# Self attention: query squares by way of products with the identity, the phases written out, and the first step's projections between the tiles of the norm

## The chip, the core and the metric

The kernel runs as one program on 1 core of one Trainium2 chip. The metric is the device time of one execution in microseconds (us); lower is better.

## The reference, cut to what matters

The program computes two decoder layers on x (4 x 256 tokens, 512 features). The change lies in the first of six sublayers, self attention of layer 0, which has 32 heads of 128 dims:

```python
def rmsnorm(x, w):
    var = jnp.mean(xf * xf, axis=-1, keepdims=True)
    return (w * (xf * jax.lax.rsqrt(var + EPS))).astype(x.dtype)
q = (hidden_states @ Wq + bq).reshape(b, n, H, HD)
k = (hidden_states @ Wk + bk).reshape(b, n, H, HD)
v = (hidden_states @ Wv + bv).reshape(b, n, H, HD)
q = rmsnorm(q, gq)
k = rmsnorm(k, gk)
scores = jnp.einsum('bnhd,bmhd->bhnm', q, k) * scale
attn = jax.nn.softmax(scores.astype(jnp.float32), axis=-1).astype(q.dtype)
out = jnp.einsum('bhnm,bmhd->bnhd', attn, v).reshape(b, n, H * HD)
return out @ Wo + bo
...
x = x + _L0_attn_ref(_layernorm(x, axis=-1), L0_attn_Wq, ...)
```

## The kernel before

All sublayers work on one residual tensor `core.x` in SBUF. Nearly every matrix product is made in three passes of fp32r operands: each operand is split into a rounded part `hi` (written by ScalarE) and the rest `lo` (written by VectorE or GpSimd), and `product` (L105 to L109) adds hi x lo, lo x hi and hi x hi in PSUM.

`self_attention` first normalises x with `Norm` in eight tiles of 128 tokens: VectorE takes the statistics, GpSimd makes scale and shift, ScalarE writes the normed tile, TensorE turns it, ScalarE and VectorE write `hT.hi` and `hT.lo`. GpSimd then adds the output bias `bo` to x. On ScalarE and VectorE the first weights are split between tiles 2 to 5 (`first_w`). `bo` lies in the buffer `raw_o`, which later takes the raw output weights, so SyncE loads those only when all eight biases are added.

Then come 32 steps (16 groups of 2 heads, each in 2 halves of 512 tokens). They are pipelined by hand over phases: each engine has a list `phase(new, cur, old)` of the operations of three steps in a fixed order, and `phases` runs it for n = 0 to 33, phases 3 to 26 as a hardware loop (`Fori`) of six rounds of four phases. The lists are followed literally: an engine that waits for one operation holds all behind it. A step projects keys and values in four token chunks (`keys_values`, bank of `proj`), projects the queries of two heads in transposed form (`queries`, 128 dims x 512 tokens), turns the normed keys (`turn_keys`), and makes eight units of scores, exponents, turned probabilities (`turn_probs`) and two-unit sums over values (`weigh`), and four output products (`output`). The turned things share two PSUM banks, `core.turn`, in the order of the table `TURN_USES`; `turn_ready` and `turn_free` count their uses.

The query's mean square needs a sum over partitions. Before: ScalarE squares the projection from PSUM (`square_queries`, L729) into `sq_q`, then makes `qT.hi` (L735); TensorE multiplies each 128 x 128 piece of `sq_q` as weights with one column of ones (`query_sums`, L865, F32 operands); VectorE scales the 128 x 4 result (`query_means`, L568) and GpSimd takes the power (L448).

Of the kernel before, what the change touches and what calls it, by code (L numbers as in the profile page):

```python
# [28 lines left out]
P = 128  # L29
# [82 lines left out]
class Norm:  # L112
# [22 lines left out]
    def vector(self, dve, after=lambda i: None):  # L135
        c, n0 = self.c, self.n0

        def statistics(i):
            dve.bn_stats(c.stats[:, i, :], c.x[:, i, :]).then_inc(self.stats_ready, 1)  # L139
            dve.wait_ge(self.stats_ready, n0 + i + 1)  # L140
            dve.bn_aggr(c.mv[:, i, :], c.stats[:, i, :]).then_inc(self.mean_ready, 1)

        def lo(i):
            dve.wait_ge(self.hi_ready, n0 + i + 1)
            chunk = self.columns(i)
            dve.tensor_tensor(self.pair.lo[:, :, chunk], c.turn[i % 2][:].rearrange("p (k t) -> p k t", k=KC),  # L146
                              self.pair.hi[:, :, chunk].bitcast(F32), ALU.subtract).then_inc(self.hT_ready, 1)

        AHEAD = 3
        for i in range(TC + AHEAD):  # L150
            if i < TC:
                statistics(i)
            if i >= AHEAD:
                lo(i - AHEAD)
                after(i - AHEAD)

    def gpsimd(self, pool):
        c, n0 = self.c, self.n0
        for i in range(TC):
            pool.wait_ge(self.mean_ready, n0 + i + 1)  # L160
            pool.tensor_scalar(c.shift[:, i:i + 1], c.mv[:, i, 0:1], -1.0, None, ALU.mult)
            pool.tensor_scalar(c.vareps[:, i:i + 1], c.mv[:, i, 1:2], LN_EPS, None, ALU.add)\
                .then_inc(self.var_eps_ready, 1)
            pool.wait_ge(self.var_eps_ready, n0 + i + 1)
            pool.tensor_tensor(c.rstd[:, i:i + 1], c.vareps[:, i:i + 1], c.neg_half[:, 0:1], ALU.pow)\
                .then_inc(self.rstd_ready, 1)
            pool.wait_ge(self.rstd_ready, n0 + i + 1)
            pool.tensor_tensor(c.shift[:, i:i + 1], c.shift[:, i:i + 1], c.rstd[:, i:i + 1], ALU.mult)\
                .then_inc(self.shift_ready, 1)
        if self.bias is not None:  # L170
            pool.wait_ge(self.bias_loaded, 16)
            for i in range(TC):
                pool.wait_ge(self.h_ready, n0 + i + 1)
                pool.tensor_tensor(c.x[:, i, :], c.x[:, i, :], self.bias, ALU.add).then_inc(c.bias_added, 1)

    def tensor(self, pe, after=lambda i: None):
        c, n0 = self.c, self.n0
        for i in range(TC):
            pe.wait_ge(self.h_ready, n0 + i + 1)
            if i >= 2:  # L180
                pe.wait_ge(self.hT_ready, n0 + i - 1)
            for k in range(KC):
                last = pe.transpose(c.turn[i % 2][:, k * P:(k + 1) * P], c.h[:, i % 2, k * P:(k + 1) * P],  # L183
                                    c.ident[:])
            last.then_inc(self.turned, 1)
            after(i)

    def scalar(self, act, after=lambda i: None):

        c, n0 = self.c, self.n0  # L190
        for i in range(TC + 1):
            if i < TC:
                act.wait_ge(self.shift_ready, n0 + i + 1)
                if i >= 2:
                    act.wait_ge(self.turned, n0 + i - 1)
# [9 lines left out]
def self_attention(nc, core, io, name, eps):  # L205
# [17 lines left out]
    O_PIECE = D // 2  # L223
    O_PIECES = 2 * HPG
    BIASES = 16 * (1 + 2 * HPG)
    LOOP = (3, 27)

# [2770 lines left out]
```

## Time and profile before

| what | value |
|---|---|
| median of 3 runs | 2459.5 us (2458.68 to 2459.65) |
| the profiled execution, its own time | 2456.37 us |
| its span in the trace | 2454.2 us |
| mean granted TensorE clock | 0.967 |
| PE busy | 2301.1 us (94%) |
| VectorE (DVE) / ScalarE (ACT) / GpSimd (POOL) busy | 1400.6 / 1167.4 / 1118.1 us |

The table gives whole-program sums. The self attention's steps occupy TensorE from about 27 us to about 1095 us of the span; what an engine's share means there has to be read from that stretch alone.

### The profile page before, as it was taken

To read this page: it belongs to the slowest core of one execution; us is meant where nothing else is said; L and a number is where in the kernel's file an instruction comes from. 1 tells how busy PE (TensorE), PEld (TensorE's weight loads), DVE (VectorE), ACT (ScalarE), POOL (GpSimd) and SP (SyncE) were. 2 spreads that over 40 slices of the span, in tenths; PEclk is the share of its full clock that TensorE was granted. 3 is DMA by queue.
4 is the path that set the end of the run, shared out by engine and by line. 5 is a ranking of instruction groups with operands and counts; after the bars stand their busy time and mean duration, and the time that the engine had idled before them with its cause. 6 is when DMAs were issued, how large, how long until landed. Compare 5 with 4: busy or idle time off the path is not lost. (4 is left out here: it accounts for less than half of the span.)

```text
span 2454.2 us, 40647 instructions
## 1 busy us (share of the span) xinstructions
PE 2301.1 (94%) x13576; PEld 1938.5 (79%) x13576; DVE 1400.6 (57%) x3273; ACT 1167.4 (48%) x2793; POOL 1118.1 (46%) x1464
## 2 busy tenths in 40 slices
PE   5999999999999999988999999889989879999977
PEld 4888888888888888866888888768868867888856
DVE  3565665555555665655666666642246445666644
ACT  4555555555555555545454445320024435556531
POOL 5555455555555555434344333132146235446432
PEclk9999999999999999998999999989989879999988
DMA  3111111111001111002111110021024021000010
GB/s 104 35 38 38 37 37 37 37 37 37 28 15 35 37 37 35 12 30 92 44 44 43 43 43 17 1 86 38 14 79 111 2 67 28 16 17 14 1 31 35
DMA packets 88573, 93.81 MB, mean 38 GB/s; under 512 B 17760, under 2 KB 64992, under 8 KB 88416
## 3 DMA queue, kind: packets, MB, share of 16 engines
q1 hardware_dynamic: 88416, 91.99, 12.1%
q8 instruction: 66, 1.08, 0.2%
q14 instruction: 91, 0.75, 0.1%
HBM read 85.68 MB, written 6.29 MB: 37 GB/s over the span
## 5 line engine op out<-in xcount | busy, mean ns | idle before, releaser
L441 POOL TENSOR_TENSOR self_probs<-self_probs,self_rsum 128x256 f32<-128x256 f32 x256 | 157.1, 614 | 305.6 <-DVE self_rsum L589 305.6
L107 PE MATMUL quad<-self_w_lo,self_hT_hi 128*128 128x512 f32 x512 | 218.0, 426 | 0.0
L1812 POOL TENSOR_SCALAR latent_probs<-latent_probs,latent_rsum 128x320 f32<-128x320 f32 x128 | 137.2, 1083 | 168.9 <-DVE latent_rsum L1870 168.8
L109 PE MATMUL quad<-self_w_hi,self_hT_hi 128*128 128x512 f32 x512 | 202.6, 396 | 0.0
L108 PE MATMUL quad<-self_w_hi,self_hT_lo 128*128 128x512 f32 x512 | 200.8, 392 | 0.0
L758 ACT CAST self_probsT_hi<-turns 128x256 fp32r<-128x256 f32 x256 | 95.5, 373 | 153.8 <-PE turns L889 142.0
L749 ACT ACTIVATE self_probs<-quad,self_nmax,self_rms_q 128x256 f32<-128x256 f32 x256 | 145.9, 570 | 4.4 <-DVE self_nmax L582 4.2
L574 DVE TENSOR_REDUCE self_top<-quad 128x1 f32<-128x256 f32 x256 | 106.7, 417 | 38.5 <-PE quad L109 38.0
L456 POOL TENSOR_TENSOR self_w_lo<-self_raw,self_w_hi 128x384 fp32r<-128x384 f32 x120 | 120.0, 1010 | 2.1 <-ACT self_w_hi L698 2.1
L596 DVE TENSOR_TENSOR self_probsT_lo<-turns,self_probsT_hi 128x256 fp32r<-128x256 f32 x256 | 106.3, 415 | 24.7 <-ACT self_probsT_hi L758 24.0
L1968 ACT ACTIVATE latent_probs<-quad,latent_nmax 128x320 f32<-128x320 f32 x128 | 66.3, 523 | 102.6 <-DVE latent_nmax L1865 102.6
L107 PE MATMUL quad<-self_hT_lo,self_w_hi 128*128 128x512 f32 x256 | 107.0, 418 | 8.1 <-DVE self_v_lo L538 8.1
L109 PEld LDWEIGHTS quad<-self_w_hi,self_hT_hi 128*128 128x128 f32 x512 | 96.3, 188 | 22.7
L742 ACT ACTIVATE self_kT_hi<-turns,self_gain 128x256 fp32r<-128x256 f32 x128 | 60.9, 476 | 102.3 <-PE turns L855 102.3
L532 DVE TENSOR_TENSOR self_tok<-quad,self_bias_k 128x256 f32<-128x256 f32 x128 | 54.1, 422 | 97.2 <-ACT self_v_hi L712 97.2
L107 PE MATMUL quad<-self_wo_lo,self_outT_hi 128*128 128x512 f32 x256 | 107.5, 420 | 1.5 <-DVE self_outT_lo L605 1.4
L108 PEld LDWEIGHTS quad<-self_w_hi,self_hT_lo 128*128 128x128 f32 x512 | 97.2, 190 | 12.0
L107 PE MATMUL quad<-context_wq_lo,context_hT_hi 128*128 128x512 f32 x256 | 106.5, 416 | 0.0
L107 PEld LDWEIGHTS quad<-self_w_lo,self_hT_hi 128*128 128x128 f32 x512 | 96.8, 189 | 11.6
L1284 DVE TENSOR_REDUCE context_ss<-context_sq 128x4 f32<-128x512 f32 x64 | 43.9, 686 | 104.6 <-ACT context_sq L1400 104.4
L422 POOL TENSOR_TENSOR self_ms<-self_ss,self_epsilon 128x2 f32<-128x2 f32 x128 | 24.9, 194 | 171.5 <-DVE self_ss L544 171.5
L109 PE MATMUL quad<-self_hT_hi,self_w_hi 128*128 128x512 f32 x256 | 102.0, 399 | 0.0
(361 smaller groups left out, 7683.3 us busy)
## 6 DMA issues: line engine op xcount, KB each, us to landing
self_raw<-in_L_attn_Wq_dram SPq DMA_DIRECT2D x16, 512.0 KB, 4.1
self_raw<-in_L_attn_Wk_dram SPq DMA_DIRECT2D x16, 512.0 KB, 5.1
self_raw<-in_L_attn_Wv_dram SPq DMA_DIRECT2D x16, 512.0 KB, 6.1
self_raw_o<-in_L_attn_Wo_dram SPq DMA_DIRECT2D x16, 512.0 KB, 6.7
context_raw_q<-in_L_xattn_q_dram SPq DMA_DIRECT2D x8, 1024.0 KB, 5.4
context_raw_o<-in_L_xattn_o_dram SPq DMA_DIRECT2D x8, 1024.0 KB, 5.2
experts_raw<-in_L_experts_dram SPq DMA_DIRECT2D x8, 1024.0 KB, 5.3
latent_raw<-in_L_xattn_q_dram SPq DMA_DIRECT2D x4, 768.0 KB, 4.9
```

What stands on the lines that cost most here:

```text
L107: pe.matmul(out, a_hi, b_lo, start=start, stop=False)
L108: pe.matmul(out, a_lo, b_hi, start=False, stop=False)
L109: return pe.matmul(out, a_hi, b_hi, start=False, stop=stop)
L441: pool.tensor_tensor(row, row, rsum[:, u % 4:u % 4 + 1].broadcast_to([P, SEQ]), ALU.mult)\
L456: pool.tensor_tensor(w.lo[:, 1 - st.par, k, cols], raw[:, k, cols], w.hi[:, 1 - st.par, k, cols].bitcast(F32), ALU.subtract)\
L574: dve.tensor_reduce(top[:, u % 4:u % 4 + 1], core.score[u % 2][:, 0:SEQ], AX.X, ALU.max, negate=True).then_inc(top_ready, 1)
L596: dve.tensor_tensor(probsT.lo[:, u // QC % 2, :, at], core.turn[bank][:, 0:SEQ].rearrange("p (k t) -> p k t", t=P), probsT.hi[:, u // QC % ...
L742: act.activation(kT.hi[:, st.ring, :, at_chunk(c)], core.turn[bank][:, 0:W].rearrange("p (h t) -> p h t", t=P), ACT.Copy, scale=gain[:, 0: ...
L749: act.activation(probs[:, u % 4, :], core.score[u % 2][:, 0:SEQ], ACT.Exp, bias=nmax[:, u % 4:u % 4 + 1], scale=rms_q[:, st.ring, head(u), ...
L758: act.copy(probsT.hi[:, u // QC % 2, :, at_chunk(u % QC)], core.turn[bank][:, 0:SEQ].rearrange("p (k t) -> p k t", t=P))\
L1812: pool.tensor_scalar(row, row, rsum[:, j % 2, qc:qc + 1], None, ALU.mult)\
L1968: act.activation(probs[:, j % 2 * QC + qc, :], core.score[qc][:, 0:KEYS], ACT.Exp, bias=nmax[:, j % 2, qc:qc + 1], accum_out=sums[:, j % 2 ...
```

## The change

1. The loop is gone: all phases are written out, and semaphore targets are constants. SyncE's loop too.
2. Step 0 is written out ahead of the phases, which now run from n = 1. x comes in two DMAs, the second behind the first weights; the identity has a semaphore of its own. Tiles 0 to 3 are normalised, then the weights are split, then tiles 4 to 7 are normalised between the first two key and value projections.
3. `bo` lies in `sq_q`, and the first output weights are loaded at once. GpSimd adds bo to tiles 0 to 3 before it scales tiles 4 to 7.
4. Query squares: ScalarE writes `qT.hi` from the projection, VectorE `qT.lo`; TensorE multiplies each 128 x 128 piece of lo and of hi with an fp32r identity (128 columns) into a turn bank, tokens on partitions; ScalarE squares that bank into `sq_q`; VectorE sums 128 x 4 x 128 to 128 x 4; GpSimd adds epsilon and takes the power.
5. All five lists of a phase are reordered, and `sq_k` has one buffer in place of two.

```diff
-                 ("p", 2, 1), ("k", 1, 0), ("q", 0, 0), ("p", 3, 1), ("q", 1, 0), ("p", 4, 1), ("p", 5, 1)]
+                 ("p", 2, 1), ("k", 1, 0), ("p", 3, 1), ("q", 0, 0), ("p", 4, 1), ("q", 1, 0), ("p", 5, 1)]
...
-            for n in range(LOOP[0]):
-                at(n, n % 4)
-            with engine.Fori(0, (LOOP[1] - LOOP[0]) // 4) as i:
-                for j in range(4):
-                    at(i * 4 + (LOOP[0] + j), (LOOP[0] + j) % 4)
-            for n in range(LOOP[1], STEPS + 2):
-                at(n, n % 4)
+        first = Step(0, 0)
+
+        def phases(phase):
+            for n in range(1, STEPS + 2):
+                phase(Step(n, 0), Step(n, 1), Step(n, 2))
...
+                load_x(0)
+                sp.dma_start(core.ident[:], io["ident"]).then_inc(ident_loaded, 16)
                 load_w(0)
+                load_x(1)
                 sp.dma_start(bo, io["L0_attn_bo"].partition_broadcast(P)).then_inc(bo_loaded, 16)
...
+                load_wo(0)
                 sp.wait_ge(w_ready, w_count(0))
                 load_w(1)
-                sp.wait_ge(core.bias_added, norm.biased + TC)
-                load_wo(0)
...
+                for i in range(TC):
+                    norm.scale(pool, i)
+                    if i == CHUNKS - 1:
+                        pool.wait_ge(bo_loaded, 16)
+                        for done in range(CHUNKS):
+                            norm.add_bias(pool, done)
...
-                def query_means(st, h):
-                    if st.live:
-                        n, bank = use(TURN_USES, "q", h, st)
-                        dve.wait_ge(turn_ready, n + 1)
-                        dve.tensor_scalar(ms_q[:, st.ring, h, :], core.turn[bank][:, 0:CHUNKS], 1.0 / P, eps,
-                                          ALU.mult, ALU.add).then_inc(turn_free, 1)
+                def query_squares(st, h):
+                    if st.live:
+                        dve.wait_ge(sq_q_ready, st.n * HPG + h + 1)
+                        dve.tensor_reduce(ss_q[:, h, :], sq_q[:].rearrange("p (c d) -> p c d", d=P), AX.X, ALU.add)\
+                            .then_inc(turn_free, 1)
...
                 def square_queries(st, h):
...
-                        act.activation(sq_q[:], core.proj[bank], ACT.Square, bias=bias_q[:, st.par, h:h + 1])\
+                        act.activation(sq_q[:], core.turn[bank], ACT.Square, scale=float(P) ** -0.5)\
                             .then_inc(sq_q_ready, 1)
...
-                        pe.wait_ge(sq_q_ready, st.n * HPG + (h + 1))
+                        q, _ = use(PROJ_USES, "q", h, st)
+                        pe.wait_ge(proj_free, q + 1 + RING)
                         pe.wait_ge(turn_free, n + 1)
                         for c in range(CHUNKS):
-                            last = pe.matmul(core.turn[bank][:, c:c + 1], sq_q[:, at_chunk(c)], ones[:],
-                                             start=True, stop=True)
+                            out, at = core.turn[bank][:, at_chunk(c)], at_chunk(c)
+                            pe.matmul(out, qT.lo[:, st.ring, h, at], ident_r[:], start=True, stop=False)
+                            last = pe.matmul(out, qT.hi[:, st.ring, h, at], ident_r[:], start=False, stop=True)
                         last.then_inc(turn_ready, 1)
...
+                for i in range(CHUNKS):
+                    norm.turn(pe, i)
+                for c in range(2):
+                    keys_values(first, c, 0)
+                    keys_values(first, c, 1)
+                    for i in range(2):
+                        norm.turn(pe, CHUNKS + 2 * c + i)
+                pe.wait_ge(norm.hT_ready, norm.hT_done)
+                pe.wait_ge(ident_ready, 1)
+                for h in range(HPG):
+                    queries(first, h, 0)
+                    queries(first, h, 1)
+                    turn_keys(first, h)
+                for c in range(2, CHUNKS):
+                    keys_values(first, c, 0)
+                    keys_values(first, c, 1)
+                    turn_queries(first, c - 2)
+                phases(phase)
```

How the change moves instructions, at three places. First ScalarE (ACT) from the last tiles of the norm into step 0; `self_wo_hi` are the output weights, `self_v_hi` the values out of the first projection. Before:

```order
17 L690 CAST self_w_hi<-self_raw 128x768
18 L196 ACTIVATE self_probs<-x_res,ln_shift,ln_rstd 128x512
19 L200 CAST self_hT_hi<-turns 128x4x128 x2
20 L706 CAST self_wo_hi<-self_raw_o 128x256 x2
21 L698 CAST self_w_hi<-self_raw 128x384
22 L712 CAST self_v_hi<-quad 128x256
23 L719 ACTIVATE self_sq_k<-self_tok 128x256
```

After:

```order
7 L208 CAST self_hT_hi<-turns 128x4x128 x2
8 L851 CAST self_w_hi<-self_raw 128x768 x4
9 L202 ACTIVATE self_probs<-x_res,ln_shift,ln_rstd 128x512 x2
10 L855 CAST self_ident_r<-ident 128x128
11 L745 CAST self_v_hi<-quad 128x256
12 L752 ACTIVATE self_sq_k<-self_tok 128x256
13 L208 CAST self_hT_hi<-turns 128x4x128
```

The two copies of the output weights, which wait for their DMA, no longer stand ahead of the first values, and the weights' copies stand together after the fourth tile.

Second VectorE (DVE) at the end of a steady phase; `self_hT`, `self_outT`, `self_probsT` are the split operands, L568 and L580 the work on the query's squares. Before:

```order
229 L582 TENSOR_SCALAR self_nmax<-self_top,self_rms_q 128x1
230 L596 TENSOR_TENSOR self_probsT_lo<-turns,self_probsT_hi 128x2x128
231 L531 REGISTER_ALU
232 L532 TENSOR_TENSOR self_tok<-quad,self_bias_k 128x256
233 L538 TENSOR_TENSOR self_v_lo<-quad,self_v_hi 128x256
234 L604 REGISTER_ALU
235 L605 SCALAR_TENSOR_TENSOR self_outT_lo<-outp,self_bias_v,self_outT_hi 128x256
236 L544 TENSOR_REDUCE self_ss<-self_sq_k 128x2
237 L568 TENSOR_SCALAR self_ms_q<-turns 128x4
```

After:

```order
195 L549 TENSOR_TENSOR self_v_lo<-quad,self_v_hi 128x256
196 L580 TENSOR_REDUCE self_ss_q<-self_sq_q 128x4
197 L555 TENSOR_REDUCE self_ss<-self_sq_k 128x2
198 L617 SCALAR_TENSOR_TENSOR self_outT_lo<-outp,self_bias_v,self_outT_hi 128x256
199 L608 TENSOR_TENSOR self_probsT_lo<-turns,self_probsT_hi 128x2x128
200 L542 TENSOR_TENSOR self_tok<-quad,self_bias_k 128x256
```

The reduction of the query's squares now stands ahead of the key sums, the output split and the split of the turned probabilities of unit 4.

Third TensorE (PE) around the first use for the queries in a steady phase. Before:

```order
314 L109 MATMUL quad<-self_hT_hi,self_w_hi 128x512
315 L107 MATMUL quad<-self_hT_lo,self_w_hi 128x512
316 L108 MATMUL quad<-self_hT_hi,self_w_lo 128x512
317 L109 MATMUL quad<-self_hT_hi,self_w_hi 128x512
318 L865 MATMUL turns<-self_ones,self_sq_q 128x1 x4
319 L107 MATMUL quad<-self_w_lo,self_hT_hi 128x512
```

After:

```order
366 L931 MATMUL turns<-self_ident_r,self_qT_hi 128x128
367 L930 MATMUL turns<-self_ident_r,self_qT_lo 128x128
368 L931 MATMUL turns<-self_ident_r,self_qT_hi 128x128
369 L107 MATMUL outp<-self_probsT_lo,self_v_hi 128x256
370 L108 MATMUL outp<-self_probsT_hi,self_v_lo 128x256
```

Four products with one column become eight with 128 columns (four pairs of lo and hi, of which the last stand here), and the sums over values of step n-1 follow them.

## Rows read from the trace of the kernel before

**Rows 1.** The page's part 1: busy time, share of the span and instructions.

```profile
PE 2301.1 (94%) x13576; PEld 1938.5 (79%) x13576; DVE 1400.6 (57%) x3273; ACT 1167.4 (48%) x2793; POOL 1118.1 (46%) x1464
```

**Rows 2.** Windows: stretch, its length, busy PE, PEld, DVE, ACT, POOL, clock, DMA share, GB/s.

```profile
80.00:120.00 40.00, 40.00 (x227) 34.38 (x227) 24.19 (x76) 20.98 (x60) 23.42 (x38) 1.00 0.17 53
...
880.00:960.00 80.00, 80.00 (x458) 68.88 (x456) 47.31 (x147) 44.66 (x124) 43.87 (x70) 1.00 0.09 29
```

**Rows 3.** Timeline of ACT (start us, duration us): second query square of four phases.

```profile
500.29 0.69 ACT L729 ACTIVATE self_sq_q<-quad,self_bias_q 128x512 f32<-128x512 f32 x1 [0.77 <-PE turns L865]
...
631.34 0.69 ACT L729 ACTIVATE self_sq_q<-quad,self_bias_q 128x512 f32<-128x512 f32 x1 [0.77 <-PE turns L865]
...
925.81 0.69 ACT L729 ACTIVATE self_sq_q<-quad,self_bias_q 128x512 f32<-128x512 f32 x1 [0.83 <-PE turns L865]
...
958.20 0.69 ACT L729 ACTIVATE self_sq_q<-quad,self_bias_q 128x512 f32<-128x512 f32 x1 [0.83 <-PE turns L865]
```

**Rows 4.** Timeline at the first end of a loop round, about 250 us.

```profile
249.03 0.37 ACT L758 CAST self_probsT_hi<-turns 128x256 fp32r<-128x256 f32 x1 [2.23 <-issue]
...
250.01 0.42 DVE L596 TENSOR_TENSOR self_probsT_lo<-turns,self_probsT_hi 128x256 fp32r<-128x256 f32 x1 [2.68 <-ACT self_probsT_hi L758]
...
250.68 0.38 PE L107 MATMUL outp<-self_probsT_lo,self_v_hi 128*128 128x256 f32 x1 [1.27 <-DVE self_probsT_lo L596]
```

**Rows 5.** Timeline of the start, up to the first scores.

```profile
9.76 0.69 DVE L139 BATCH_NORM_STATS2 ln_stats<-x_res 128x6 f32<-128x512 f32 x1 [9.76 <-DMA ident<-in_ident_dram]
...
17.55 0.56 ACT L200 CAST self_hT_hi<-turns 128x512 fp32r<-128x512 f32 x1
18.02 0.83 ACT L690 CAST self_w_hi<-self_raw 128x768 fp32r<-128x768 f32 x1
...
25.00 10.66 POOL L174 TENSOR_TENSOR x_res<-x_res,self_raw_o 128x512 f32<-128x512 f32 x8
...
26.72 0.78 PE L107 MATMUL quad<-self_w_lo,self_hT_hi 128*128 128x512 f32 x1
...
39.10 0.71 ACT L706 CAST self_wo_hi<-self_raw_o 128x256 fp32r<-128x256 f32 x2 [11.40 <-DMA self_raw_o<-in_L_attn_Wo_dram]
...
41.53 0.77 PE L107 MATMUL quad<-self_hT_lo,self_w_hi 128*128 128x512 f32 x1 [8.13 <-DVE self_v_lo L538]
...
56.88 0.28 PE L107 MATMUL quad<-self_kT_lo,self_qT_hi 128*128 128x256 f32 x1
```

**Rows 6.** DMA issues of the first 60 us: KB, us to landing.

```profile
x_res<-in_x_dram SPq DMA_DIRECT2D x1, 2048.0 KB, 8.2
```

**Rows 7.** Windows: DMA while x arrives (last column GB/s).

```profile
4.00:6.00 2.00, 0.00 (x0) 0.00 (x0) 0.00 (x0) 0.00 (x0) 0.00 (x0) 1.00 1.02 357
```

**Rows 8.** Timeline of PE around one call of the one-column products.

```profile
502.98 0.40 PE L109 MATMUL quad<-self_w_hi,self_hT_hi 128*128 128x512 f32 x1
503.22 0.95 PE L865 MATMUL turns<-self_ones,self_sq_q 128*128 128x1 f32 x8
504.03 0.49 PE L107 MATMUL quad<-self_w_lo,self_hT_hi 128*128 128x512 f32 x1
504.36 0.40 PE L108 MATMUL quad<-self_w_hi,self_hT_lo 128*128 128x512 f32 x1
```

**Rows 9.** Timeline of PE: fp32r products of 256 columns, the narrowest of that type.

```profile
247.50 0.28 PE L107 MATMUL quad<-self_kT_lo,self_qT_hi 128*128 128x256 f32 x1
247.62 0.28 PE L108 MATMUL quad<-self_kT_hi,self_qT_lo 128*128 128x256 f32 x1
```

**Rows 10.** Groups by line: count | busy us, mean ns of one | idle before.

```profile
L865 PE MATMUL turns<-self_ones,self_sq_q 128*128 128x1 f32 x512 | 60.6, 240 | 0.0
...
L1284 DVE TENSOR_REDUCE context_ss<-context_sq 128x4 f32<-128x512 f32 x64 | 43.9, 686 | 104.6 <-ACT context_sq L1400 104.4
```

**Rows 11.** One line, L2542 (an F32 product): ns min/median/max, first and last start.

```profile
L2542 PE MATMUL quad<-adapted_b,adapted_lowT x16: 592/598/1219, 2440.1 to 2450.4; 128*128 128x512 f32 x16
```

**Rows 12.** Timeline of DVE: the work on the query's sums.

```profile
108.44 0.16 DVE L568 TENSOR_SCALAR self_ms_q<-turns 128x4 f32<-128x4 f32 x1 [0.86 <-PE turns L865]
```

More of the change, by code:

```diff
@@ new lines, in lo, with vector @@
+    def lo(self, dve, i):
+        c, chunk = self.c, self.columns(i)
+        dve.wait_ge(self.hi_ready, self.n0 + i + 1)
+        dve.tensor_tensor(self.pair.lo[:, :, chunk], c.turn[i % 2][:].rearrange("p (k t) -> p k t", k=KC),
+                          self.pair.hi[:, :, chunk].bitcast(F32), ALU.subtract).then_inc(self.hT_ready, 1)
+    def vector(self, dve, after=lambda i: None, tiles=range(TC)):
+        AHEAD = 3
+        for n in range(len(tiles) + AHEAD):
+            if n < len(tiles):
+                self.statistics(dve, tiles[n])
+            if n >= AHEAD:
+                self.lo(dve, tiles[n - AHEAD])
+                after(tiles[n - AHEAD])
@@ L176, in tensor, with normalise @@
     def tensor(self, pe, after=lambda i: None):
+        for i in range(TC):
+            self.turn(pe, i)
+            after(i)
+    def normalise(self, act, i):
         c, n0 = self.c, self.n0
[L178 to L195, printed above, removed]
-                act.activation(c.h[:, i % 2, :], c.x[:, i, :], ACT.Identity, bias=c.shift[:, i:i + 1],
-                               scale=c.rstd[:, i:i + 1]).then_inc(self.h_ready, 1)
-            if i >= 1:
-                act.wait_ge(self.turned, n0 + i)
-                act.copy(self.pair.hi[:, :, self.columns(i - 1)],
-                         c.turn[(i - 1) % 2][:].rearrange("p (k t) -> p k t", k=KC)).then_inc(self.hi_ready, 1)
-                after(i - 1)
+        act.wait_ge(self.shift_ready, n0 + i + 1)
@@ new lines, in normalise, with hi, scalar @@
+        if i >= 2:
+            act.wait_ge(self.turned, n0 + i - 1)
+        act.activation(c.h[:, i % 2, :], c.x[:, i, :], ACT.Identity, bias=c.shift[:, i:i + 1],
+                       scale=c.rstd[:, i:i + 1]).then_inc(self.h_ready, 1)
+    def hi(self, act, i):
+        c = self.c
+        act.wait_ge(self.turned, self.n0 + i + 1)
+        act.copy(self.pair.hi[:, :, self.columns(i)],
+                 c.turn[i % 2][:].rearrange("p (k t) -> p k t", k=KC)).then_inc(self.hi_ready, 1)
+    def scalar(self, act, after=lambda i: None, tiles=range(TC)):
+        for n in range(len(tiles) + 1):
+            if n < len(tiles):
+                self.normalise(act, tiles[n])
+            if n >= 1:
+                self.hi(act, tiles[n - 1])
+                after(tiles[n - 1])
@@ L681, in _ @@
+                phases(phase)
             @block.scalar
@@ L817, in _ @@
+                for i in range(2):
+                    out_weights_hi(first, i)
+                phases(phase)
             @block.tensor
```

459 lines of the change are left out of this document (251 added, 208 removed).

## The prediction

> **What bounds the kernel now.** I read the page first, for the shares: TensorE is busy for 94% of the span, VectorE for 57%, the others for less [rows 1]. A share over six sublayers proves nothing about this one, so I next read windows inside the attention steps. There TensorE is busy for 40.00 of 40 us and 80.00 of 80 us at full granted clock, while VectorE stands at 60% and ScalarE and GpSimd lie under 60% [rows 2]. So in a steady phase only what TensorE itself must do counts; work of the others is free as long as it comes in time. Third, the length of a phase, from the same operation in neighbouring phases on the timeline. In the phases after the loop it is 958.20 - 925.81 = 32.39 us; inside the loop four phases take 631.34 - 500.29 = 131.05 us, where 4 x 32.39 would be 129.56 [rows 3]. Last, the timelines of the two places where TensorE does stand still: the loop's end [rows 4] and the start [rows 5].
>
> **Term 1, no loop: -7.5 us.** At the end of a round the first operation of ScalarE's next phase comes after 2.23 us in which it waits for nothing that the profile shows; VectorE waits for it, and TensorE's next sum over values stands 1.27 us behind VectorE [rows 4]. The period says 131.05 - 129.56 = 1.49 us a round, more than that idle time. Six rounds have five jumps back: 5 x 1.49 = 7.5. The bounds are 5 x 1.27 = 6.4, the idle time alone, and 7.5. Nothing takes the place of this stall if instructions written out arrive in time, and the phases after the loop, which are written out already, show TensorE at 80.00 of 80 [rows 2].
>
> **Term 2, the start: -9 us.** Before, statistics begin at 9.76, when x has landed; the first projection starts at 26.72 and the first scores, which open phase 1, at 56.88 [rows 5]. Between them lies an idle time of 8.13 us: ScalarE's copy of the values stands behind two copies of output weights, which waited 11.40 us for a DMA that itself waited for eight bias additions of 10.66 us in all [rows 5]. After the change `bo` has its own place and the copies stand at the end of step 0, so this wait goes.
> The new start, step by step. Half of x is 1 MB; at 357 GB/s [rows 7] that is 2.9 us less of the 8.2 us that x needed [rows 6], so statistics begin near 6.9. The third tile's `hT.hi` began 7.8 us after them (17.55), and the tiles follow 1.5 us apart, so the fourth is done at about 6.9 + 7.8 + 1.5 + 0.6 = 16.8. Four weight copies of 0.83 us [rows 5] end at 20.1, the last `w.lo` of about 1 us at 21.1: the first projection starts 5.6 us earlier. From there to the first scores it took 56.88 - 26.72 = 30.2 us, of which 8.1 idle, so 22.1 of work. Now 16 transposes of tiles 4 to 7 lie between, about 3.6 us. GpSimd first adds four biases (10.66 / 8 = 1.33 us each) and only then scales tiles 4 to 7 at 1.5 us each: with `bo` there at about 15 us, tile 4 has its scale near 22 and tile 7 near 27, and its `hT` near 33, when the queries want it. I count 1 us of waiting for that. So phase 1 starts at 21.1 + 22.1 + 3.6 + 1 = 47.8, 9.1 us earlier. I take 9. Bounds: 6 if the last tiles, the late `bo` or a low clock after the gap before the first projection cost 3 us more, 12 if nothing waits and x is there at 6.
>
> **Term 3, the squares: +3.2 us on TensorE.** Removed: per head and step four F32 products, shown as eight records (512 in all for 64 calls [rows 10]). From 503.22 to 504.03 they take 0.81 us, and the product behind them has its successor 0.33 us later where 0.23 is usual: 0.91 us a call [rows 8]. Added: eight fp32r products of 128 columns, each with a load of 128 x 128 weights. The trace has no fp32r product that narrow. The nearest row has 256 columns and stands 0.12 us before the next [rows 9]; from below, a one-column product with such a load still takes 0.81 / 8 = 0.10 us [rows 8], so that the load rather than the columns sets it. I take the nearest row, 8 x 0.12 = 0.96 us: 64 x (0.96 - 0.91) = 3.2 us. Bounds of this reading: 0 us, and 64 x 0.15 = 9.6 us if the 0.1 us behind the group is also paid.
> A rule of the Trainium skill weighs against the row here ("TensorE: Matmul & The Clock Gate", Back-to-back issue gap): it gives some 81 ns for each pair of load and product at 128 columns. By it, an estimate from that page, the eight would take 0.65 us and the term would be -17 us. The one-column rows, at 0.10 us, speak against it.
>
> **What lies beside.** VectorE gives up a scaling of 0.16 us [rows 12] and gets a reduction of 128 x 512, 0.69 us by the same shape elsewhere [rows 10]: two heads, +1.05 us in a phase of 32.4 us, from 60% to some 63%. ScalarE's square stays at 512 elements, GpSimd gets a small addition. All of this is covered by TensorE's full phase; if that cover fails it costs 1.05 us a phase (rival 2). The turn bank is now held for a square and a reduction, 0.69 + 0.69 us and handovers, some 2 us; between the two uses TensorE has six 256-column and twelve 512-column products and a turn, 0.7 + 2.8 + 0.2 = 3.7 us. The single `sq_k` buffer and the other reorderings I cost at nothing, as no engine but TensorE is over 63%.
>
> **Sum.** -7.5 - 9 + 3.2 = -13.3 us. The profiled execution took 2456.4 us (span 2454.2 and 2.2 around it), 3.1 us less than the median, 2459.5. Against its own time that is 2443.1; on the median's footing 2446.2. I forecast 2446. A measurement of this kernel can tell some 0.2% (5 us) from no change.
>
> **Rivals.**
> *1. Narrow fp32r products run like F32 ones.* An F32 product of 512 columns takes 598 ns a record [rows 11] where fp32r takes 400 [rows 8], so about 0.2 us more for 512 columns, and each F32 product makes two records [rows 10]. If a product of 128 columns were run that way, in two records at 2.4 GHz with two column times each, it would need 4 x 128 / 2.4 = 213 ns, and with two loads of 0.115 us 0.23 us. Eight take 1.84 us, so 64 x 0.93 = +60 us on the engine that sets the time: 2459.5 - 16.5 + 60 = 2503. It decides as soon as a narrow product takes over 0.147 us (0.91 / 8 = 0.115, and 16.5 us / 512 more). For it: no fp32r product under 256 columns stands anywhere in this trace, the program makes its 64-column products in F32, and a type whose wide products are quick need not be so when narrow. Against: each row of fp32r from 512 to 256 columns falls in step with the columns, 0.23 to 0.12.
> *2. VectorE's new order holds TensorE.* VectorE waits for the square before it splits the turned probabilities of unit 4, whose bank TensorE wants back for unit 5 soon after. If this comes late, the added 1.05 us stands on the path in 31 phases: +33 us, 2479. It decides from 0.43 us a phase (13.3 / 31). Against it: the 3.7 us above.
> *3. The columns set the pace.* If a 128-column product takes half of a 256-column one, 0.06 us, a call takes 0.58 us with what is behind it: 64 x -0.33 = -21 us in place of the 0 of the lower bound, 2422. That is the direction of the page's 81 ns; the one-column rows speak against it.
> *4. The loop's gain doesn't come,* because engines wait for instructions in the longer code as they did at the jump: 2446 + 7.5 = 2454. Against: the written-out phases behind the loop show no such gap.
>
> **How the numbers follow.** Forecast 0.55, with a range of its own from 2437 (12, 7.5 and 0 give 2440, less the profile's 3.1 us) to 2454 (6, 6.4 and +9.6 partly together); rival 1 0.28, rival 2 0.08, rival 3 0.04, rival 4 0.05. Slower by over 0.2% are rivals 1 and 2: 0.36. Rival 4 lies on the edge of 0.2%, so 0.03 of it count as the same. Faster is the rest, 0.61. With 0.36 on the other side, 8 in 10 needs rival 1 in the range: 2437 to 2506.
>
> **What would show it.** Right: four phases take 4 x 32.5 us without a longer one among them; the first scores come near 48 us; the identity products stand 0.12 us apart; TensorE has full windows from about 75 us on. Wrong: identity products 0.2 us or more apart and phases of 34 us or more (rival 1), idle times of TensorE before turned probabilities that end with VectorE (rival 2), waits for the last tiles of the norm at 25 to 40 us over 3 us.

## The result and the profile after

The changed kernel takes **2441.9 us** (median of 4, 2439.84 to 2442.43) against 2459.1 us (median of 4, 2457.28 to 2459.65) before: ratio 0.993, 95% interval 0.9914 to 0.9945, so 17.2 us less, where 13.3 were forecast. Its profiled execution took 2441.75 us, of which the span is 2440.0, at a mean clock of 0.966. That is 14.6 us under the profiled execution of before, which lay 2.7 us under its own median. The account below is made trace against trace.

The page's part 1 answers to [rows 1]: VectorE works 49 us more, TensorE 3 us less.

```profile
PE 2298.2 (94%) x13576; PEld 1937.1 (79%) x13576; DVE 1449.8 (59%) x3273; ACT 1179.4 (48%) x2794; POOL 1130.5 (46%) x1527
```

**A steady phase.** First windows of the changed kernel (stretch, its length, busy PE, PEld, DVE, ACT, POOL, clock, DMA), of which the first answers to [rows 2]; the others are the end of the self attention.

```profile
880.00:960.00 80.00, 80.00 (x457) 68.78 (x455) 52.22 (x150) 44.90 (x124) 46.61 (x78) 1.00 0.09 29
...
1050.00:1060.00 10.00, 7.93 (x49) 6.54 (x49) 6.56 (x22) 4.81 (x16) 2.14 (x4) 1.00 0.00 0
1060.00:1070.00 10.00, 8.25 (x31) 6.65 (x32) 4.39 (x14) 2.97 (x11) 2.12 (x4) 0.66 0.01 2
1070.00:1080.00 10.00, 7.02 (x29) 5.03 (x27) 3.56 (x9) 2.24 (x6) 0.61 (x1) 0.83 0.00 0
```

Then ScalarE's timeline (start, duration): the first query square of three phases in a row, for [rows 3].

```profile
910.17 0.60 ACT L763 ACTIVATE self_sq_q<-turns 128x512 f32<-128x512 f32 x1 [0.47 <-PE turns L931]
...
942.47 0.60 ACT L763 ACTIVATE self_sq_q<-turns 128x512 f32<-128x512 f32 x1 [0.47 <-PE turns L931]
...
974.76 0.60 ACT L763 ACTIVATE self_sq_q<-turns 128x512 f32<-128x512 f32 x1 [0.47 <-PE turns L931]
```

TensorE is still without a gap, and a phase takes 32.30 and 32.29 us (32.29 in the median of all) where it took 32.39. This is the sign that I had wrong: I expected each phase to grow by 0.1 us. Of the 31 periods only one is over 0.1 us longer than the others. So 31 x 0.09 = 2.8 us are saved, and the long round ends of [rows 3] are gone.

One call of the identity products, on TensorE's timeline; it answers to [rows 8].

```profile
520.95 0.40 PE L109 MATMUL quad<-self_w_hi,self_hT_hi 128*128 128x512 f32 x1
521.18 0.23 PE L930 MATMUL turns<-self_ident_r,self_qT_lo 128*128 128x128 f32 x1
521.24 0.27 PE L931 MATMUL turns<-self_ident_r,self_qT_hi 128*128 128x128 f32 x1
521.35 0.28 PE L930 MATMUL turns<-self_ident_r,self_qT_lo 128*128 128x128 f32 x1
...
521.91 0.27 PE L931 MATMUL turns<-self_ident_r,self_qT_hi 128*128 128x128 f32 x1
522.03 0.33 PE L107 MATMUL outp<-self_probsT_lo,self_v_hi 128*128 128x256 f32 x1
522.19 0.28 PE L108 MATMUL outp<-self_probsT_hi,self_v_lo 128*128 128x256 f32 x1
```

Read the starts, not the durations: products overlap. From the first to the product behind the group are 0.85 us for eight; that product's successor comes 0.16 us later where 0.12 is usual for 256 columns, so a call costs 0.89 us. The one-column call cost 0.91.

**The start**, from several engines' timelines, for [rows 5].

```profile
6.55 0.69 DVE L137 BATCH_NORM_STATS2 ln_stats<-x_res 128x6 f32<-128x512 f32 x1 [6.55 <-DMA x_res<-in_x_dram]
...
14.64 6.41 POOL L172 TENSOR_TENSOR x_res<-x_res,self_sq_q 128x512 f32<-128x512 f32 x4 [1.02 <-DMA self_sq_q<-in_L_attn_bo_dram]
...
17.03 5.70 DVE L695 TENSOR_TENSOR self_w_lo<-self_raw,self_w_hi 128x768 fp32r<-128x768 f32 x4
...
22.78 0.80 PE L107 MATMUL quad<-self_w_lo,self_hT_hi 128*128 128x512 f32 x1 [7.14 <-DVE self_w_lo L695]
...
34.79 0.50 PE L107 MATMUL quad<-self_hT_lo,self_w_hi 128*128 128x512 f32 x1 [2.23 <-DVE self_hT_lo L144]
...
48.15 0.33 PE L107 MATMUL quad<-self_kT_lo,self_qT_hi 128*128 128x256 f32 x1
```

The wait of 8.13 us is gone. Statistics begin 3.2 us earlier, the first projection 3.9 us and the first scores 8.7 us earlier. But the four low parts of the weights, four instructions of VectorE in 5.70 us, take 1.43 us each on average: the first and the last 0.96 and 0.95, the two between them 2.02 and 2.01, while GpSimd adds biases up to 21.0. A wait of 2.23 us for the last tile of the norm is new.

With the wait of 8.13 us something else has gone, the granted clock that fell during it. Two windows of the kernel before, behind that wait:

```profile
42.00:46.00 4.00, 4.00 (x11) 3.08 (x11) 1.18 (x3) 0.59 (x2) 3.73 (x8) 0.52 0.00 0
46.00:50.00 4.00, 4.00 (x24) 3.29 (x22) 1.53 (x3) 2.50 (x5) 2.48 (x3) 1.00 0.00 0
```

TensorE had stood still from 33.40; its granted clock was 0.70 from 34 to 38 and 0.50 (1.2 GHz) from 38 to 42, and up to 45.8 its 512-column products start 0.43 us apart, 0.23 after that. In the changed kernel the clock is 1.00 in every window from 28 to 48.

**The end.** The last projection product starts at 1062.39 us before and at 1042.67 after (-19.7), the last output product at 1095.87 and 1079.34 (-16.5). So 3.2 us are given back in the drain (the stretch between these two products), where the windows above show TensorE with waits and at a lower clock: 0.66 from 1060 to 1070 is a mean of 1.2 GHz for 6.8 us and 2.4 GHz for the rest.

### The profile page after: what moved, and what is told of

It reads as the page before. It is cut to its first block and busy times, and to the rows that moved or that the text cites. A ratio compares the mean times of both kernels' runs of the same rounds, so it can differ in the third digit from the quotient of the medians.

```text
span 2440.0 us, 38069 instructions
## 1 busy us (share of the span) xinstructions
PE 2298.2 (94%) x13576; PEld 1937.1 (79%) x13576; DVE 1449.8 (59%) x3273; ACT 1179.4 (48%) x2794; POOL 1130.5 (46%) x1527
## 5 line engine op out<-in xcount | busy, mean ns | idle before, releaser
L107 PE MATMUL quad<-self_w_lo,self_hT_hi 128*128 128x512 f32 x512 | 212.5, 415 | 7.1 <-DVE self_w_lo L695 7.1
L109 PE MATMUL quad<-self_wo_hi,self_outT_hi 128*128 128x512 f32 x256 | 102.4, 400 | 0.0
L626 DVE TENSOR_TENSOR x_res<-quad,x_res 128x512 f32<-128x512 f32 x128 | 87.9, 687 | 23.9 <-PE quad L109 23.8
L109 PE MATMUL quad<-context_wq_hi,context_hT_hi 128*128 128x512 f32 x256 | 101.4, 396 | 0.0
```

The source lines that it names most:

```text
L107: pe.matmul(out, a_hi, b_lo, start=start, stop=False)
L109: return pe.matmul(out, a_hi, b_hi, start=False, stop=stop)
L626: dve.tensor_tensor(core.x[:, c, :], core.proj[bank], core.x[:, c, :], ALU.add)\
```

## The experiments

Nine kernels, two of them a second time (e10 is e6 again, e11 is e8 again), and the changed kernel once more (c1), in three sessions: e1 to e4, e5 to e8, and the last four rows. Each session used one chip, with the kernel before beside it. "Start" is the first scores' start, "end" the last output product of self attention, both in the one profiled execution.

| run | median us | ratio (95% interval) | start | end |
|---|---|---|---|---|
| e1_written_out | 2451.8 | 0.9975 (0.9965 to 0.9986) | 57.21 | 1088.4 |
| e2_bo_own_place | 2451.1 | 0.9965 (0.9951 to 0.9979) | 49.12 | 1087.3 |
| e3_ones_new_frame | 2443.0 | 0.9934 (0.9917 to 0.9951) | 47.86 | 1082.4 |
| e4_x_whole | 2443.0 | 0.9936 (0.9919 to 0.9952) | 49.47 | 1078.8 |
| e5_hi_products_only | 2411.1 | 0.9799 (0.9781 to 0.9817) | 48.88 | 1052.2 |
| e6_bias_after_scales | 2436.4 | 0.9909 (0.9893 to 0.9924) | 46.23 | 1077.0 |
| e7_reduction_twice | 2438.7 | 0.9917 (0.9903 to 0.9932) | 49.97 | 1079.6 |
| e8_loop_and_stall_only | 2440.3 | 0.9919 (0.9904 to 0.9934) | 48.66 | 1081.0 |
| c1_changed_again | 2438.1 | 0.9921 (0.9899 to 0.9943) | 47.75 | 1078.5 |
| e10_bias_after_scales_2 | 2435.3 | 0.991 (0.9892 to 0.9929) | 45.50 | 1076.3 |
| e11_loop_and_stall_only_2 | 2441.7 | 0.9932 (0.9915 to 0.995) | 48.79 | 1078.8 |
| e9_x_in_four | 2434.2 | 0.9905 (0.9886 to 0.9923) | 43.64 | 1073.6 |

The kernel before took 2459.8 us beside e1 to e4, 2460.1 beside e5 to e8 and 2456.9 in the last session. An interval is some 3 to 5 us to each side, so single microseconds are read from the traces.

**e1: the loop alone undone.** The kernel before, with every phase and SyncE's loads written out.

```diff
-            for n in range(LOOP[0]):
-                at(n, n % 4)
-            with engine.Fori(0, (LOOP[1] - LOOP[0]) // 4) as i:
-                for j in range(4):
-                    at(i * 4 + (LOOP[0] + j), (LOOP[0] + j) % 4)
-            for n in range(LOOP[1], STEPS + 2):
+            for n in range(STEPS + 2):
                 at(n, n % 4)
...
```

> The kernel before with all phases written out and nothing else changed. Theory (the loop's jumps cost 1.49 us a round, five times): 7.5 us faster than before, some 2451.6, and the period of four phases falls from 131.05 to 129.6 us everywhere. Rival (engines wait for instructions in the longer code too, or the jump's idle time is spent elsewhere): under 2 us faster, with stalls of 1 to 2 us elsewhere in the phases.

8.0 us less. The second query squares on ScalarE's timeline of e1, in what was the loop:

```profile
562.21 0.69 ACT L723 ACTIVATE self_sq_q<-quad,self_bias_q 128x512 f32<-128x512 f32 x1 [0.83 <-PE turns L859]
...
594.60 0.69 ACT L723 ACTIVATE self_sq_q<-quad,self_bias_q 128x512 f32<-128x512 f32 x1 [0.83 <-PE turns L859]
```

32.39 us, and so in every phase from the third on; in the trace of before five periods are longer than that by 1.4 to 1.7 us, 7.5 together, and one by 0.1: 7.6 us. Term 1 holds.

**e2: the bias's own place alone.** The kernel before, with `bo` in `sq_q`, the output weights loaded at once, and the first query square behind the bias additions.

```diff
-        bo = raw_o[:, 0, :]
         sq_q = sb("sq_q", [P, TOKENS])
+        bo = sq_q[:]
...
+                load_wo(0)
                 sp.wait_ge(w_ready, w_count(0))
                 load_w(1)
-                sp.wait_ge(core.bias_added, norm.biased + TC)
-                load_wo(0)
...
```

> The kernel before with the output bias in the buffer of the query's squares and the first output weights loaded at once; loop, x in one DMA and the norm untouched. Theory A (the 8.13 us of idle TensorE at the start is all that the new start wins, as x in halves is used up by the transposes and waits between the projections): 8 to 9 us faster than before, 2450 to 2451, first scores near 48.5 us. Theory B (half of the gain comes from x in halves and the interleaving): 4 to 5 us faster, first scores near 52 us, because the stall is then followed by another wait.

8.7 us less, and the first scores at 49.12 in place of 56.88. So most of the start's gain hangs on this one wait. The tiles of the norm between projections, x in halves and step 0 in an order of its own bring only the last microsecond, 49.12 to 48.15.

The gain is not all idle time, though. The start is best split on e8, which has the same start as e2, and whose clock rises as early in the first projections as in the trace of before. On its TensorE timeline the product behind the old wait is

```profile
34.80 0.47 PE L107 MATMUL quad<-self_hT_lo,self_w_hi 128*128 128x512 f32 x1 [1.32 <-DVE self_v_lo L531]
```

1.32 us of the 8.13 us stay, so 6.8 are gone; and from this product to the first scores it takes 48.66 - 34.80 = 13.9 us, where before took 56.88 - 41.53 = 15.4. TensorE has the same work in both; its clock stays at 1.00 in e8. So some 1.5 us of the start's gain go with the clock.

**e3: the old squares in the new frame.** The changed kernel with the squares made from the projection and summed by one-column products, as before. The first head's call also goes back to its old place in the table of the turn bank, ahead of unit 3; the second head's stays in the new one.

```diff
-                 ("p", 2, 1), ("k", 1, 0), ("p", 3, 1), ("q", 0, 0), ("p", 4, 1), ("q", 1, 0), ("p", 5, 1)]
+                 ("p", 2, 1), ("k", 1, 0), ("q", 0, 0), ("p", 3, 1), ("p", 4, 1), ("q", 1, 0), ("p", 5, 1)]
...
-                        act.activation(sq_q[:], core.turn[bank], ACT.Square, scale=float(P) ** -0.5)\
+                        act.activation(sq_q[:, h, :], core.proj[bank], ACT.Square, bias=bias_q[:, st.par, h:h + 1])\
...
```

> The changed kernel with its start, its written-out phases and its lists, but the query's squares made as before: ScalarE squares the projection, TensorE multiplies four pieces with a column of ones (the first call moved ahead of the third projection, as one buffer for the squares forces it). Theory (eight loads of weights set the price of either way, 0.90 against 0.91 us a call): within 2 us of the changed kernel, phases of 32.3 to 32.4 us. Rival (the identity products are what shortened the phase from 32.39 to 32.30): 3 us or more above the changed kernel, phases of 32.40. Second rival (the new way costs something in the first and last phases only, through VectorE's reductions): 2 to 3 us below the changed kernel.

1.1 us above the changed kernel's first result, well inside the intervals: the total can't tell. The period can. Second query squares on ScalarE's timeline of e3:

```profile
164.99 0.69 ACT L763 ACTIVATE self_sq_q<-quad,self_bias_q 128x512 f32<-128x512 f32 x1 [0.74 <-PE turns L927]
...
197.33 0.69 ACT L763 ACTIVATE self_sq_q<-quad,self_bias_q 128x512 f32<-128x512 f32 x1 [0.74 <-PE turns L927]
```

32.34 us: half of the 0.09 us comes with the new order of the lists, for which I have no row that says where, and half (0.04 to 0.05, two calls of 0.02) with the squares and the place of the first call, which this run does not separate. Five periods of e3 are 0.2 to 0.65 us longer than that, 1.9 us together, where the changed kernel has one such of 0.3; TensorE's waits in them come to 0.8 us only, so part of this stays open.

**e4: x in one piece.** The changed kernel with one DMA for all of x ahead of the weights.

```diff
-                load_x(0)
+                sp.dma_start(core.x[:], x_dram).then_inc(x_loaded[0], 16)
...
-                load_x(1)
...
```

> The changed kernel with x in one DMA ahead of everything, all else the same. Theory A (statistics start 3.2 us later and everything up to the first scores moves with them): 3 us slower than the changed kernel, first scores near 51 us. Theory B (the start is held by the late output bias and GpSimd's additions, which do not depend on x): under 1 us slower.

Statistics start at 9.31 and the first projection at 24.60, but the first scores at 49.47, 1.3 us later than in the changed kernel. Of 2.8 us that x comes later, the start passes on 1.3, between the two theories; in the median, 2443.0, it does not stand out.

**e5: the low products left out.** The changed kernel turns only `qT.hi`: the low part of the queries is left out of their squares, 256 products fewer.

```diff
-                            pe.matmul(out, qT.lo[:, st.ring, h, at], ident_r[:], start=True, stop=False)
-                            last = pe.matmul(out, qT.hi[:, st.ring, h, at], ident_r[:], start=False, stop=True)
+                            last = pe.matmul(out, qT.hi[:, st.ring, h, at], ident_r[:], start=True, stop=True)
```

> The changed kernel with only one of the two identity products for each 128 queries (the lo part of the queries isn't turned: their squares leave it out). 4 products fewer in each query call, 64 calls, 256 products fewer. If a load and product of 128x128 take 0.11 us of TensorE (products stand 0.11 us apart in the changed kernel's trace) and TensorE is what sets the phase, 256 x 0.11 = 28 us less: 2414 us, and phases of 4 steps 32.30 - 1.76 = 30.5 us apart. If the two chains of a bank shared (0.06 us each on columns alone), 15 us less: 2427. If the phases were set by another engine's chain, the phases stay at 32.3 and the time at 2442.

First query squares of e5 on ScalarE's timeline:

```profile
699.64 0.60 ACT L763 ACTIVATE self_sq_q<-turns 128x512 f32<-128x512 f32 x1
...
731.03 0.60 ACT L763 ACTIVATE self_sq_q<-turns 128x512 f32<-128x512 f32 x1
```

The period is 31.39 us. My expectation of 30.5 counted sixteen products in a phase; there are two calls and so eight fewer: 32.29 - 31.39 = 0.90 us, 0.113 us for each load and product. Times 256 that is 29 us, and the run shows 0.993 - 0.9799 = 0.013, 32 us, give or take 6. So TensorE alone sets the phase, and a 128-column fp32r product with its load costs 0.11 us, not the 0.06 us of its columns (rival 3) nor the 0.23 of an F32 pair (rival 1).

**e6, e10: the bias additions behind the scales.** The changed kernel with all eight additions behind the norm's scales.

```diff
-                    if i == CHUNKS - 1:
-                        pool.wait_ge(bo_loaded, 16)
-                        for done in range(CHUNKS):
-                            norm.add_bias(pool, done)
+                pool.wait_ge(bo_loaded, 16)
...
-                        for i in range(2):
-                            norm.add_bias(pool, CHUNKS + 2 * c + i)
+                        for i in range(CHUNKS):
+                            norm.add_bias(pool, CHUNKS * c + i)
...
```

> The changed kernel with GpSimd's eight additions of the bias all behind the norm's eight scales, in two fours (before: four ahead of the eighth scale, in the stretch in which VectorE makes the low parts of the first weights). If GpSimd's additions are what makes VectorE's low parts take 1.43 us in place of 0.96, they go back to about 0.96 and the first projection starts about 1.8 us earlier (near 21.0 us in place of 22.8): 1 to 1.8 us less, near 2440.5 us; it could be eaten up by the clock, whose first rise would then lie behind more products. If the 1.43 us come from the place or the stripes of x that land then, they stay at 1.43 and the time at 2442 (or 1 us more, the bias being late for the first squares of queries).

One line of VectorE (ns min/median/max, first and last start), in the changed kernel and then in e6, and e6's first projection:

```profile
L695 DVE TENSOR_TENSOR self_w_lo<-self_raw,self_w_hi x4: 947/1485/2022, 17.0 to 21.8; 128x768 fp32r<-128x768 f32 x4
```

```profile
L692 DVE TENSOR_TENSOR self_w_lo<-self_raw,self_w_hi x4: 954/955/959, 17.2 to 19.8; 128x768 fp32r<-128x768 f32 x4
...
20.77 0.80 PE L107 MATMUL quad<-self_w_lo,self_hT_hi 128*128 128x512 f32 x1 [5.01 <-DVE self_w_lo L692]
```

All four are back at 0.955 us, and the first projection comes at 20.77 in place of 22.78. GpSimd's additions did hold VectorE. As the changed kernel was measured in another session, I ran both once more.

> The kernel with the bias additions behind the norm's scales once more, beside the changed kernel. In its trace the first scores came 1.9 us earlier (46.23 us) and the last output product 2.4 us earlier (1076.95): if both carry to the end, 2 us under the changed kernel of this call; if the drain and the later parts give it back, the same within 1 us.

2435.3 beside 2438.1 us on the same chip, the start 2.3 and the end 2.2 us earlier. The two medians and both pairs of traces agree; the intervals of the ratios alone overlap.

**e7: more work for VectorE.** The changed kernel, each query reduction made twice.

```diff
+                        dve.tensor_reduce(spare[:, st.n % 2, h, :], sq_q[:].rearrange("p (c d) -> p c d", d=P), AX.X,
+                                          ALU.add)
...
```

> The changed kernel, in which VectorE makes each reduction of the squared queries twice (the second into an unused tile): 0.6 to 0.7 us more VectorE work for each of the 64 query calls, 43 us in all. If VectorE's order has slack and TensorE sets the phase: no change, 2442 us, phases 32.30 us apart. If VectorE's order were near the bound (the rival of the prediction in which it holds TensorE): TensorE waits in each phase, up to 1.3 us for each, 2442 + 20 to 40 us.

One window of e7, to be held against the changed kernel's first, and its windows at the end:

```profile
1050.00:1060.00 10.00, 7.73 (x50) 6.36 (x49) 7.53 (x24) 6.01 (x18) 4.28 (x8) 1.00 0.01 2
1060.00:1070.00 10.00, 7.13 (x44) 5.78 (x43) 5.55 (x18) 3.98 (x12) 2.75 (x5) 1.00 0.00 0
...
880.00:960.00 80.00, 80.00 (x459) 68.77 (x459) 55.41 (x155) 45.28 (x124) 46.12 (x77) 1.00 0.10 29
```

VectorE works 3.2 us more in 80, TensorE stays full, the period stays 32.3 and the time 2438.7. Rival 2 is refuted with room: another 0.69 us a call, on top of the change's, moves no phase. Only step 0 gets longer: the first scores come 1.8 us later than in the changed kernel. That is hardly VectorE's doing, for TensorE's two long waits ahead of them are the same in both traces (7.14 and 2.24 us in e7, 7.14 and 2.23 in the changed kernel). What differs is the clock behind the second one. The changed kernel, and then e7:

```profile
36.00:40.00 4.00, 4.00 (x20) 3.22 (x20) 1.14 (x2) 1.05 (x2) 2.19 (x2) 1.00 0.00 0
```

```profile
36.00:40.00 4.00, 4.00 (x15) 3.12 (x15) 0.00 (x0) 0.24 (x1) 2.51 (x3) 0.70 0.00 0
```

From that wait's end to the first scores it takes 14.8 us in e7 and 13.4 in the changed kernel. e5 shows the same (0.72 in this window) and also starts late. Why the clock fell there in these two traces, and in no other that is built on the changed kernel, stays open.

**e8, e11: the two main gains without the rest.** The kernel before with the edits of e1 and e2 together.

> The kernel before with its steps written out and with the bias of the output in a place of its own (so that the first query's squares don't wait for the bias additions), everything else as before: norm whole, x in one, squares through the ones vector. If the two gains add up (8.0 and 8.7 us measured one by one) and the rest of the change is worth nothing: 2459.5 - 16.7 = 2442.8 us, the same as the changed kernel. If the end gives back part of it: near 2445. If what is left of the change (interleaving, halves, identity squares) carries a gain of its own of some 3 us or more, this kernel stays at 2445 or above while the changed one is at 2442.

> The kernel before with its steps written out and the bias in a place of its own, once more beside the changed kernel. By the traces its phases are 32.41 us apart and the changed one's 32.31, which in 31 phases is 3 us, and its first scores 0.5 us later, while its last output product lay only 1.6 us behind the changed one's. So: 1.6 to 3.5 us above the changed kernel of this call if the rest of the change carries a gain of its own; the same within 1 us if it doesn't.

0.9919 and 0.9932 of before, 20 and 17 us: the sum of e1 and e2 (16.7), and nearly the whole change. In the last session e11 lies 3.6 us above the changed kernel, within the 1.6 to 3.5 expected or just over, but the intervals overlap. The two traces of this same kernel also show what the clock does in the drain. Windows of e8 and then of e11:

```profile
1050.00:1060.00 10.00, 7.87 (x46) 6.05 (x45) 7.01 (x23) 5.42 (x18) 3.63 (x6) 1.00 0.00 0
1060.00:1070.00 10.00, 8.74 (x45) 7.33 (x44) 5.93 (x19) 4.33 (x14) 2.41 (x4) 0.83 0.01 2
1070.00:1080.00 10.00, 7.38 (x32) 5.67 (x31) 3.91 (x10) 2.25 (x6) 0.61 (x1) 0.83 0.00 0
```

```profile
1050.00:1060.00 10.00, 7.87 (x47) 6.11 (x46) 7.21 (x24) 5.18 (x16) 3.77 (x7) 1.00 0.00 0
1060.00:1070.00 10.00, 8.45 (x49) 6.80 (x48) 6.04 (x20) 4.50 (x15) 2.41 (x4) 1.00 0.01 2
1070.00:1080.00 10.00, 6.57 (x33) 4.78 (x32) 4.90 (x11) 2.25 (x6) 0.61 (x1) 1.00 0.00 0
```

From the last projection product to the last output product e8 takes 33.7 us and e11 31.3. After the same 7.87 us of work in ten, the clock fell in one execution and stayed up in the other, and that is worth 2.4 us. The changed kernel's drain is 36.7 us at 0.66, e7's 34.5 at 1.00 in that window.

**c1: the changed kernel again.**

> The changed kernel once more, unchanged, as the measure for the other three on the same chip: 0.993 of the kernel before, 2441.9 to 2443 us where that takes 2459.5.

0.9921, so 19 us; with the first result's 17 this shows how far two sessions lie apart. Its trace repeats the first one's drain, 36.6 us against 36.7.

**e9: the first half of x in three pieces.** e6 with statistics that wait for tile 0 alone, then tile 1, then tiles 2 and 3.

```diff
+        X_FIRST = [(0, 1, 0), (1, 2, 2), (2, CHUNKS, 3)]
...
-                load_x(0)
+                for at, to, done in X_FIRST:
+                    sp.dma_start(core.x[:, at:to, :], x_dram[:, at:to, :]).then_inc(x_loaded[done], 16)
...
```

> The kernel with the bias additions behind the scales, and the first half of x loaded in three pieces (tile 0, tile 1, tiles 2 and 3) on semaphores of their own, so that the statistics of tile 0 wait for 256 KB and not for 1 MB. If the landing of x's first half sets the start: statistics from about 4.0 us in place of 6.7, low parts of the weights and first projection about 2.5 us earlier (near 18.3 in place of 20.8), unless the weights (they land at about 11.4) then hold it; 1.5 to 2.5 us less than the kernel that it is made from. If GpSimd's chain of 1.5 us a tile or the weights take over: under 1 us.

The start of e9, from VectorE's and TensorE's timelines:

```profile
3.63 0.69 DVE L137 BATCH_NORM_STATS2 ln_stats<-x_res 128x6 f32<-128x512 f32 x1 [3.63 <-DMA x_res<-in_x_dram]
...
7.82 0.69 DVE L137 BATCH_NORM_STATS2 ln_stats<-x_res 128x6 f32<-128x512 f32 x1 [2.49 <-DMA x_res<-in_x_dram]
...
15.15 3.56 DVE L698 TENSOR_TENSOR self_w_lo<-self_raw,self_w_hi 128x768 fp32r<-128x768 f32 x4
...
18.77 0.79 PE L107 MATMUL quad<-self_w_lo,self_hT_hi 128*128 128x512 f32 x1 [5.00 <-DVE self_w_lo L698]
```

Statistics start 2.8 us earlier than in e10 (6.43), the third tile waits 2.49 us for its piece, and the first scores come at 43.64 in place of 45.50. The end is 2.7 us earlier, the median only 1.1 us lower, 2434.2, between what I expected of the two theories. Of the kernels that leave nothing out it is the quickest, 22.7 us under the kernel before of its session; its lead over e10 is within the uncertainty.

## Why the prediction was right, and where it was not

**Term 1, no loop: right.** -7.5 forecast; the trace's long periods add up to 7.6 and e1 alone gives 8.0. The Trainium skill, "Runtime: NRT & Kernel Launch", Instruction fetch mechanics, says that a taken branch to a page of code outside the present window has to fetch it before the engine goes on. The trace agrees in so far as the first operation behind the jump waits 2.23 us for nothing that it shows [rows 4], and the wait went with the branch. No run separates such a fetch from the jump's other work. Rival 4 is refuted.

**Term 2, the start: right in size, but by steps that missed and made up for each other.** -9 forecast, -8.7 in the trace. The first projection was put at 21.1 and came at 22.78: I had `w.lo` at about 1 us, right behind its `w.hi`, and not that GpSimd's four bias additions would stand against it (four took 5.70 us in place of 3.57, e6). The waits for the last tiles, put at 1 us, were 2.23. In turn the rest of the way to the first scores took 1.3 us less than the 26.7 that I had summed (25.37), though the wait made it 1.2 longer. The sixteen transposes, put at 3.6 us, take 1.9. And I took 22.1 us of before as work at full pace: in 6.4 of them (2.1 at the first projections and 4.3 behind the long wait) the 512-column products start 0.43 us apart in place of 0.23, in the changed kernel in 4.7. That is, by my estimate from these spacings, 0.8 us more. Together -1.7 - 0.8 + 1.2 = -1.3. What carries the term is the wait that e2 removes, with the low clock that came with it.

**Term 3, the squares: wrong sign.** I took 0.12 us, the distance of the 256-column row, for the 128-column product, so 0.96 us a call; it is 0.11 (0.113 by e5), the call 0.89 and not 0.96, and the term -1.4 us (31 x 0.045) and not +3.2. That the columns do not set the distance, which the one-column row suggested, was right; that the load does is not shown, as every product here has a load of its own. The lower bound of this term (0) was set too high: I had let the new call cost at least what the old one did. The rule of the Trainium skill that I weighed ("TensorE: Matmul & The Clock Gate", Back-to-back issue gap, 81 ns) does not hold for these fp32r operands: they stand 0.11 us apart, and the -17 us drawn from it did not come.

**Costed at nothing, and not nothing.** The new order of the lists made a phase 0.05 us shorter (e3), -1.5 us. The drain gives back 3.2 us. About 0.9 us of it is that the second identity call now stands behind the last projection product, where the one-column call of before stood ahead of it (1058.23): this is a matter of where I cut. Some 2 us go with the clock, by an estimate: ahead of the last output product it is at 1.2 GHz for 10.2 us in the changed kernel and for 5.6 before, and by e8 and e11 6.8 us of it cost 2.4. Both traces of the changed kernel have it so; e8 and e11 show that it can differ between two executions of one kernel, and what decides it stays open.

**The sum**, up to the last output product: start -8.7, loop -7.6, phases -2.8, drain +3.2, together -15.9 against the trace's -16.5. The 0.9 us that the cut puts into the drain are missing ahead of it, and the changed kernel has 0.4 us of longer periods of its own; with both it is -16.4. Behind that product both kernels run the same code, and there the changed one's trace is 2.3 us longer (1360.6 us against 1358.3; over the fourteen traces this rest takes 1354.3 to 1366.9).

Trace against trace the change thus brought 14.6 us where 13.3 were forecast, and that they lie so near is in part luck. Term 3 and the order of the phases came out 6 us better than forecast (+3.2 forecast, -2.8 measured), and the drain and the rest of the program, both costed at nothing, 5.5 us worse. The 17.2 us of the medians are more mainly because the profiled execution of before lies 2.7 us under its median.

**Rivals.** 1 (narrow products at F32's pace, which I gave 0.28) and 3 (columns set the pace) are refuted by e5's 0.113 us, 2 by e7, 4 by e1. Rival 1's chance was too high: at 0.23 us for a product the load would have had to count twice, and no fp32r row did that.

## What to carry to other kernels

A wait that one engine's queue hides behind a buffer's double use was worth more here than reordering around it: moving one 2 KB-a-row bias to another buffer brought as much as writing out all phases, and both together nearly all of the change. When a long wait is priced, look also at the clock of the stretch behind it. When a narrow product is to be priced, take the shortest distance that the trace shows between products that each have a load, and give bounds on both sides of the old cost. Between VectorE and GpSimd ask not only who waits for whom, but which of them run side by side on SBUF operands while the critical one works.

## What the runs showed of the hardware that I had not expected

- VectorE's subtraction of 128 x 768 takes 0.955 us alone and up to 2.02 us beside GpSimd's additions, which in turn take up to 2.01 us in place of 1.28. The Trainium skill, "SBUF — State Buffer", SBUF: two separate sides, describes a VectorE instruction with two SBUF inputs and a GpSimd instruction that reads SBUF as taking a shared pair of ports for the whole instruction, the other blocked meanwhile. The trace agrees: 2.02 is 0.955 and most of one addition.
- A load and product of 128 x 128 in fp32r follow one another at 0.113 us, those of 256 columns at 0.12: below 256 columns fewer columns save almost nothing here.
- The granted clock in the drain: 1.00, 0.83 or 0.66 in the same ten microseconds of kernels with nearly the same work, and 2.4 us between two executions of one kernel. At the start of the kernel before it was 0.50 at the end of the 8.13 us wait and stayed there for 4.3 us of work; behind a wait of 2.2 us it fell in e5 and e7 and not in the changed kernel.
